# Splitting the feed-forward weights one chunk per attention step, and with ScalarE in the second layer

## The diff under test

VectorE now splits one chunk in each of steps 0 to 3, inside the step: after the second half of the residual and before it takes the q product of the next step. For chunks 4 to 10 ScalarE makes the high part with an activation (Copy) and GpSimd only the low part. ScalarE does this in step 7 (chunks 4, 5), step 9 (chunks 6, 7), step 12 (8, 9) and step 13 (10): in feed-forward steps after the eight relus, in attention steps after its second copy of turned probabilities. Before, GpSimd split chunks 4 to 10 by itself, and the starts of its operations in the trace lie between 201.3 and 311.1 us, in steps 7, 8 and 11. Chunks 11 to 16 are split as before.

```diff
-SPLIT_AFTER = {"vector": {0: [0, 1], 1: [2, 3]},
-               "gpsimd": {8: [4, 5], 9: [6, 7], 12: [8, 9, 10], 20: [15, 16]}}
+SPLIT_AFTER = {8: [4, 5], 9: [6, 7], 12: [8, 9, 10], 20: [15, 16]}
+HIGH_AT = {7: [4, 5], 9: [6, 7], 12: [8, 9], 13: [10]}
...
+        def chunk_free(eng, c):
+            eng.wait_ge(raw_in[c % 2], 16 * (c // 2 + 1))
             if c:
                 eng.wait_ge(w_split, c)
-            if c >= 4 and last_use:
-                filled(eng, last_use)
-            eng.tensor_copy(dst[:, 0, c0:c0 + width], raw_slot(c)).then_inc(w_hi, 1)
+            if c >= 4 and CHUNKS[c][6]:
+                filled(eng, CHUNKS[c][6])
+
+        def low_weights(eng, c):
+            hi, lo = chunk_parts(c)
             eng.wait_ge(w_hi, c + 1)
...
+            eng.tensor_tensor(out=lo, in0=raw_slot(c), in1=hi.bitcast(F32), op=ALU.subtract).then_inc(w_split, 1)
+
+        def split_weights(eng, c):
+            chunk_free(eng, c)
+            eng.tensor_copy(chunk_parts(c)[0], raw_slot(c)).then_inc(w_hi, 1)
+            low_weights(eng, c)
...
-                split_after(pool, "gpsimd", u)
+                for c in SPLIT_AFTER.get(u, []):
+                    if c < LATE:
+                        low_weights(pool, c)
+                    else:
+                        split_weights(pool, c)
...
+            def high_weights(c):
+                chunk_free(act, c)
+                act.activation(chunk_parts(c)[0], raw_slot(c), ACT.Copy).then_inc(w_hi, 1)
...
                     copy_item(u, 2)
+                    for c in HIGH_AT.get(u, []):
+                        high_weights(c)
                     prep(u + 1)
...
+                    for c in HIGH_AT.get(u, []):
+                        high_weights(c)
                     if u in (HEADS_FIRST - 3, HEADS_FIRST - 2):
                         root(u + 3, 0)
...
                 residual(u, "xn", [1])
+                if u < B:
+                    split_weights(dve, u)
                 for key in prep_keys(u + 1)[2:]:
...
-                split_after(dve, "vector", u)
```

More of the change, by code:

```diff
@@ L547, in raw_slot, with chunk_parts @@
             return (late_raw if c >= LATE else early_raw)[:, c % 2, 0:CHUNKS[c][3]]
-        def split_weights(eng, c):
-            _, _, _, width, region, c0, last_use = CHUNKS[c]
+        def chunk_parts(c):
+            _, _, _, width, region, c0, _ = CHUNKS[c]
             dst = {"proj": proj_hl, "wide": wide_hl, "values": values_hl}[region]
+            return dst[:, 0, c0:c0 + width], dst[:, 1, c0:c0 + width]
+        def chunk_free(eng, c):
             eng.wait_ge(raw_in[c % 2], 16 * (c // 2 + 1))
```

## What the kernel has to compute

```python
for l in range(2):
    q, k, v = h @ wq[l], h @ wk[l], h @ wv[l]
    attn = softmax(where(causal, einsum('btd,bsd->bts', q, k) * inv_sqrt_d, -inf))
    z = einsum('bts,bsd->btd', attn, v) @ wo[l]
    h = _layer_norm(h + z, ga[l], ba[l])
    m = relu(h @ wup[l] + bup[l]) @ wdown[l] + bdown[l]       # wup 256x1024, wdown 1024x256
    h = _layer_norm(h + m, gm[l], bm[l])
h = h + L0_attn(_layernorm(h), W_key, W_query, W_value, W_proj)   # 16 heads
...
```

## The kernel as it stood

| what | value |
|---|---|
| median of 3 runs | 1204.29 us (1200.17 to 1206.12) |
| the profiled execution: time, span of its core | 1204.04 us, 1202.3 us |
| busy: TensorE, VectorE, ScalarE, GpSimd | 992.1, 742.3, 426.5, 256.0 us |
| shares of the chain that ended last | TensorE 69%, VectorE 16%, issue 5%, ScalarE 4%, DMA 2%, GpSimd 1% |
| mean granted clock of TensorE | 0.88 |
| GpSimd's copy (hi) of a 128x1024 chunk, from the raw buffer of the first two layers: smallest, median, largest | 1040, 1108, 1322 ns |
| four normalisation operations of line 1785 in step 12, GpSimd idle | 1.67 us |
| one low-part subtraction of line 2067 in step 7, GpSimd idle | 0.68 us |

### One profiled run, no edit

The page is one execution under the profiler, slowest core; times in us unless marked ns, Lnnn a source line. Parts: engine busy times, 40 slices in busy tenths (PEclk is TensorE's granted clock), DMA queues, the critical chain, the costliest instruction groups (busy, mean ns, idle before and its releaser), DMA issues.

```text
span 1202.3 us, 16345 instructions
## 1 busy us (share of the span) xinstructions
PE 992.1 (83%) x5748; PEld 783.2 (65%) x5748; DVE 742.3 (62%) x2051; ACT 426.5 (35%) x814; POOL 256.0 (21%) x229
## 2 busy tenths in 40 slices
PE   6778998778797987887888899999887864599993
PEld 5666887666686765454454456777665753499992
DVE  2556677555777776585757634665645655488870
ACT  2223322223322234464545532112134232366661
POOL 6000002200300000122212112000000126478874
PEclk8989999899998997697877779789988975699996
DMA  9160000100000423143232010000000031477754
GB/s 241 35 239 1 1 1 20 35 1 1 10 1 1 124 63 89 46 129 83 67 104 68 15 36 1 1 0 1 1 18 1 31 117 47 126 185 203 194 109 102
DMA packets 54585, 76.50 MB, mean 64 GB/s; under 512 B 8522, under 2 KB 34508, under 8 KB 54224
## 3 DMA queue, kind: packets, MB, share of 16 engines
q1 hardware_dynamic: 46320, 65.92, 17.9%
q0 software_dynamic: 8192, 9.65, 5.0%
HBM read 51.53 MB, written 27.74 MB: 66 GB/s over the span
## 4 chain that ended last, share of the span: by engine, by line
PE 69%; DVE 16%; issue 5%; ACT 4%; DMA 2%; POOL 1%; SPq 1%; POOLq 0%; DVEq 0%; ACTq 0%
PE ring L930 36%; PE s_bank L930 16%; PE pt_bank L930 6%; PE o_bank L930 5%; PE ring L957 2%; DVE s_bank L1993 2%; DVE stats L1765 2%; DVE xT_hl L1868 2%; DVE xn L1785 1%; PE pt_bank L1398 1%; DVE xn L1792 1%; ACT xT_hl L1460 1%; DMA group<-least_hl 1%; DVE xn L1796 1%; POOL summed L911 1%
## 5 line engine op out<-in xcount | busy, mean ns | idle before, releaser
L930 PE MATMUL ring<-wide_hl,hid_hl 128*128 128x256 f32 x1344 | 172.9, 287 | 9.3 <-DVE xT_hl L1868 4.3
L930 PEld LDWEIGHTS ring<-wide_hl,hid_hl 128*128 128x128 f32 x1344 | 166.2, 194 | 14.8 <-DVE xT_hl L1868 6.3
L1993 DVE CUSTOM_DVE_ANT_0 s_bank<-s_bank,causal 128x512 f32<-128x512 f32 (+3 forms) x256 | 120.7, 511 | 84.9 <-PE s_bank L930 84.6
L930 PE MATMUL s_bank<-group 48*128 48x128 f32 (+7 forms) x384 | 97.9, 439 | 28.9 <-DVE least L1993 12.8
L868 POOL TENSOR_SCALAR_AFFINE_SELECT weights<-weights 128x512 f32<-128x512 f32 x64 | 40.2, 640 | 360.6 <-ACT weights L1532 360.6
L930 PEld LDWEIGHTS s_bank<-group 48*128 48x128 f32 (+1 forms) x384 | 52.5, 220 | 72.9 <-DVE least L1993 41.5
L930 PE MATMUL ring<-xT_hl,wide_hl 128*128 128x512 f32 x384 | 93.2, 396 | 3.2 <-DVE xT_hl L1868 3.2
L930 PEld LDWEIGHTS ring<-xT_hl,wide_hl 128*128 128x128 f32 x384 | 70.8, 187 | 20.7 <-DVE xT_hl L1868 3.7
L911 POOL DMA_INDIRECT summed<-probT,target x48 | 77.1, 1607 | 32.6 <-issue 11.6
L1532 ACT ACTIVATE weights<-s_bank 128x512 f32<-128x512 f32 (+1 forms) x96 | 50.2, 523 | 94.6 <-PE s_bank L930 92.7
L1460 ACT ACTIVATE xT_hl<-ring 128x512 fp32r<-128x512 f32 x62 | 35.5, 596 | 108.7 <-PE ring L957 108.3
(11 more groups left out here) (248 smaller groups left out, 1926.5 us busy)
## 6 DMA issues: line engine op xcount, KB each, us to landing
qk<-in_w_rows SPq DMA_DIRECT2D x32, 512.0 KB, 4.5
stacks<-stacked SPq DMA_DIRECT2D x32, 256.0 KB
group<-stacks SPq DMA_DIRECT2D x64, 128.0 KB, 2.9
slots_x<-kvm SPq DMA_DIRECT2D x20, 256.0 KB, 4.5
probT<-slots_x SPq DMA_DIRECT2D x16, 260.0 KB
group<-stacks SPq DMA_DIRECT2D x64, 64.0 KB, 3.0
fold_raw<-in_fold_w SPq DMA_DIRECT2D x2, 1024.0 KB, 6.9
vodd<-in_L_tok_wup SPq DMA_DIRECT2D x4, 512.0 KB, 7.4
```

What stands on the lines that cost most here:

```text
L930: return pe.matmul(out, lhsT, rhs, start=start, stop=stop, **kw)
L1993: ins = dve.tensor_tensor_reduce(out=cells, in0=cells, in1=causal[:, T - w:T], scale=1.0, scalar=3.0e38, op0=ALU.add, op1=ALU.min, accum_o ...
```

## Timing with the edit

Change in run time: +0.47%.

The changed kernel took 1208.29 us (median of 19 runs, 1203.0 to 1213.34) against 1203.94 us for the kernel before (19 runs, 1195.58 to 1212.67). The ratio is 1.0047 with a 95% interval from 1.0027 to 1.0067: it is slower by about half a per cent. The execution that was profiled took 1203.0 us, the shortest of the 19, so a second trace of the changed kernel is used beside it further down.

The account below looks back on a forecast made before the run. In two places of the attention and feed-forward steps something other than TensorE's own work was taken to set the pace. First layer -7.3 and second layer -0.5 us sum to -7.8: 1196.5 us, range 1191 to 1203.

Parts of the forecast that it names:

- First layer: Steps 0 to 3: shorter xn wait and held clock win 9.6 us, later q takes cost 2.3; net -7.3 us.
- Second layer: Chunks 4 to 10: less GpSimd work and freed steps against pieces put into later steps; net -0.5 us.
- Step 7: Splitting of chunks 4 and 5: GpSimd does 4.8 instead of 7.6 us of work and starts later; -2.7 us.
- Step 9: Second layer: the GpSimd pieces put here run beside a normalisation and cost about 1.7 us.
- Steps 12 and 13: Second layer: the GpSimd pieces put here run beside normalisations and cost about 1.1 and 1.2 us.
- Steps 8 and 11: Second layer: the GpSimd pieces that leave these steps free another 1.8 us.
- The other side: Clock stays low, q takes cost 0.8 us in four steps, moved pieces 2 us each: about 1207 us; slower, chance 0.07.

Follow-up runs that it names:

- the first layer's part alone: VectorE splits one chunk in each of steps 0 to 3, GpSimd makes both parts of chunks 4 to 10 as in the kernel before: 1202.13 us, ratio 0.9967.
- the second layer's part alone: Changed kernel, but VectorE splits chunks 0 to 3 two at a time as in the kernel before: 1211.14 us, ratio 1.0082 to the kernel before.

## Afterwards

### Why the prediction was wrong

**The main cause.** The change moved GpSimd's subtractions of the second layer's weights, the low parts of chunks 4 to 9, to places where VectorE runs operations with both inputs in SBUF that TensorE is waiting for. With these subtractions cut to 8 columns the changed kernel took 1192.68 us instead of 1208.29, 15.6 us less; the same cut in the kernel before was worth 1 us (ratio 0.9992, 0.9962 to 1.0022). So the same work costs some 15 us of the kernel's time at the new places, and 1 us, at most 4.6 by the interval, at the old ones. The other half of the move, ScalarE's copies, shows no cost: with the subtractions cut in both, the changed kernel is 8.4 us faster than the kernel before, and the first layer's part alone is worth 4.0 of that.

**How it acts.** A group of VectorE operations with both inputs in SBUF that meets GpSimd's subtraction stands still while that runs, and goes on when it ends. At the end of step 7 the first subtraction ends at 193.22 + 2.89 = 196.11 us and VectorE's normalisation group of 1.67 us, begun at 193.77, ends at 197.58, 1.47 us later; the second ends at 199.78 and the next group, begun at 197.70, ends at 201.25, again 1.47 us later. In step 9 it is 255.54 and 257.01. An operation with an input in PSUM, beside the second subtraction of step 9, took its usual 0.47 us. The Trainium skill, page "SBUF — State Buffer", section "SBUF: two separate sides", says that VectorE and GpSimd share a port pair as an exclusive lock, that a VectorE operation with two SBUF inputs needs it against a GpSimd operation that reads SBUF, and that the loser blocks for the whole instruction; these three pairs of end times agree.

**First layer: right in mechanism, about right in size.** The forecast was 7.3 us won: in each of steps 1 and 2 TensorE's wait for xn was to be 3.4 us shorter and the clock that no longer falls behind it to give 1.4 us, less 0.75 us in each of steps 0 to 2 for a q product that VectorE takes later. Five traces have this part, so there are ten such waits. All ten are 1.74 us (4.95 and 5.29 in the kernel before; 1.5 forecast), which won 3.2 us in step 1 and 3.6 in step 2, and the late q product cost 0.6 us a step. Behind the wait the granted clock stayed at 1.00 in four of the ten stretches, and 1.9 to 2.4 us were won there; in the other six it was 0.71 to 0.76 and 0.4 to 0.7 us were won. That is 1.2 us on average; what decides between the two the traces do not show. Up to step 4 the five traces win 9.2, 6.6, 6.6, 5.0 and 5.0 us, 6.5 on average. Timed, this part alone is worth 4.0 us (ratio 0.9967, interval 0.9930 to 1.0005).

**Second layer: the step that failed.** The forecast was a net gain of 0.5 us; with this part alone the kernel was 9.9 us slower (ratio 1.0082, 1.0049 to 1.0116). The 2.7 us that step 7 was to win did not come, and the lower clock behind TensorE's waits in the second layer had been put at nothing. Term by term:

- Step 7 was to win 2.7 us, since GpSimd has less to do and begins later. VectorE's last two low-part subtractions did get free (1.29 us instead of 4.28), but the later start pushed GpSimd's second subtraction onto the second half of the normalisation, 3.55 us instead of 1.67. From step 4 to the transposes of step 8 the four traces with this work moved win only 1.0 to 1.6 us. TensorE's idle time now lies in one piece of about 4 us (4.04 in the first trace), and 6.8 us behind it ran at a granted clock of 0.50: from there to the middle of step 8 (237.22 us in the kernel before) the four traces lose 2.1 to 2.6 us. So the two stretches together cost 0.7 to 1.5 us. With the first layer's part alone, GpSimd's work left where it was, they cost 1.9 us, behind a wait of 2.17 us and with the clock at 0.72; step 7 therefore got no dearer by the move, but the win was not there. With the subtractions cut there was no wait, the clock was 1.00 and the loss behind it 0.3 us. What the forecast left out is the stretch behind a wait.
- Step 9 was to cost 1.7 us and cost 1.9 to 2.0.
- Steps 12 and 13 were to cost 1.1 and 1.2 us. Both traces of the whole change lose 2.7 us in step 12, as VectorE's last low parts are held as well as the normalisation (TensorE waits 1.06 us for the one and 1.06 us for the other), and 2.6 us in step 13; the second layer's part alone loses 2.8 and 1.1. In step 13 the wait is 1.07 us, as forecast. The other 1.5 us of the two traces come at its start, where the granted clock is 0.89 over 15 us, and 1.00 in the kernel before and with the second layer's part alone.
- Steps 8 and 11 were to give 1.8 us; from step 9 to step 12 the traces of the whole change and of the second layer's part alone win 0 to 1.5, and step 8's share lies in the stretches above.
- Nothing had been put in for steps 14 and 15, in which both traces of the whole change lose another 1.9 us, at a granted clock of 0.74 and 0.76 in two windows of 13 and 7 us where the kernel before has 0.87 and 1.00 at the same work. The second layer's part alone has 1.00 in both and wins 1.7 us there, and the kernel before with its subtractions cut has 0.79 and 0.78 and loses 2.6. So these steps move with the clock from trace to trace; that the moved work sets it there is not shown.

From step 4 to the end of step 15 the two traces of the whole change lose 8.9 and 10.6 us, and the run with the first layer's part alone loses 1.2. The difference is 7.7 and 9.4 us, near the 9.7 us that lie between these two kernels by their ratios (1.0047 and 0.9967), and it is more than the first layer won.

**What was left open.** In the trace of the second layer's part alone the loss at the end of step 15 is 3.5 us, that run being the shortest of its twelve; how the rest of its timed 9.9 us is split between the steps and the 16-head stage was not settled. Nor was why the kernel before gains so little by the cut: in its one trace 4.2 us are won between steps 4 and 8, and that and more is lost at a lower clock between step 9 and the end of step 15, so the 1 us may be what is left of a larger saving in step 7.

The range of 1191 to 1203 us missed the measured 1208.29 by 5 us. The other side had been named, GpSimd's moved pieces at 2 us each with no return of the clock, at about 1207 us; it had been given 0.07. That 1207 lies so near the measured time is in part luck. Its moved pieces at 2 us are borne out (1.9 to 2.8 us in steps 9 and 12, 1.1 to 2.6 in step 13), but the full clock did come back in four of ten stretches of the first layer, the q product cost 0.6 us in three steps and not 0.8 in four, and ScalarE, which was to be blocked behind GpSimd, stood still for 3.05 us in step 7 while TensorE's waits for it, from 185 to 440 us, grew by 0.3 us in all.

### What to carry to other kernels

Before moving work to or within GpSimd, look at what VectorE does beside it: operations with an input in PSUM go on (0.47 us in this trace, with and without), those with both inputs in SBUF wait for the whole GpSimd instruction. Moving half of an operation to another engine shifts the start of the other half, so read the timeline of the new place, not the busy time saved at the old one. And price an idle time of TensorE with the stretch behind it: here 4 us of waiting were followed by 6.8 us at half the clock. Price it as a chance, though, and not as a certainty: behind a wait of 1.74 us the clock stayed at 1.00 in four of ten cases, and behind the same wait of 3.48 us in step 11 it was 1.00 in one kernel's trace and 0.54 in another's.

### What the runs showed of the hardware that was not expected

GpSimd's two memsets of 128x2048 in step 13 (1.81 us each, from 354.84 us) did not hold VectorE: the two normalisation groups beside them took 1.66 and 1.67 us, as they do alone (1.67). Timeline of the changed kernel:

```profile
354.84 1.81 POOL L863 MEMSET v<- 128x2048 f32 x1
355.19 1.66 DVE L1806 SCALAR_TENSOR_TENSOR xn<-h,mv,rows 128x256 f32<-128x256 f32 x4
356.59 1.81 POOL L864 MEMSET vodd<- 128x2048 f32 x1
...
356.97 1.67 DVE L1813 SCALAR_TENSOR_TENSOR xn<-xn,rstd,rows 128x256 f32<-128x256 f32 x4
```

A single trace can mislead: the first one of the changed kernel has a shorter span than that of the kernel before (1201.3 and 1202.3 us), although its median is 4.35 us longer, and a trace of the same kernel on another execution spans 1211.0 us.
